# A graph attention layer on eight cores: four blocks of 256 rows, masks as the stationary operand, and GpSimd making every low half

### What does this kernel compute?

```python
def reference(x, adj, W, a):          # x 8192x128 f32, adj 8192x8192 int32 (0/1), about 0.4% ones
    h = x @ W
    a_src, a_dst = a[:128, 0], a[128:, 0]
    e = leaky_relu((h @ a_src)[:, None] + (h @ a_dst)[None, :], 0.2)
    valid = (adj > 0) & (h.sum(axis=1) != 0)[None, :]
    att = where(valid, softmax(where(valid, e, -1e9), axis=1), 0.0)
    L, top = valid.sum(axis=1), att.max(axis=1)
    attention = where(att >= 1e-4, att, 0.0) * L[:, None]
    attention = where((top > 1e-4)[:, None], attention, 0.0)
    y = elu(h + attention @ h)
    return layernorm(x + y, axis=-1)
```

### What was edited?

There are four blocks of 256 rows, and a unit is 8 chunks, so a block has 8 units. A mask byte is now read in one fp8 format (fp8e5) with the branch in one bit. The masks become the stationary operand: a matmul takes 128 rows of a chunk as weights and moves 256 columns, the high and low bf16 halves of the scaled features side by side, into a bank per 128 rows, so that the transposes and copies behind the main pass fall away. The branch test is made on ScalarE for a pair of blocks at once (512 wide); VectorE makes no such test, and ScalarE no product. One VectorE operation makes both products of 4 chunks, and one GpSimd operation their low halves. Both cuts become one AND in place and one AND of a constant. The order and the places of the row chain move as below.

```diff
-BLOCKS = (384, 384, 256)
+BLOCKS = (256, 256, 256, 256)
...
-CH = 4
+CH = 8
...
+PAIR = 2 * BLK
+QUAD = 4
+NQ = NC // QUAD
...
-PRODUCTS_ON_ACT = (0, 4, 8)
-PRODUCTS_FIRST = 11
-LEAD_0 = 4
-LEAD = 6
-AT_SUMS_ROWS, AT_ROWS_1, AT_ROWS_2 = 10, 12, 13
-AT_COPY_SUMS, AT_LOG, AT_THRESHOLD = 13, 13, 14
-DVE_TESTS = 1
...
+PRODUCTS_FIRST = 6
+PRODUCTS_PER_UNIT = 2
+LOW_ON_POOL = tuple(p for p in range(NQ) if p >= 0)
+
+MASKS_0 = (1, 2, 3, 4, 5, 8, 9, 10)
+
+UP_HALVES_FIRST = 3
+UP_HALVES_0 = (4, 5, 6, 7, 8, 9, 10, 11)
+UP_HALVES_1 = (12, 13, 14, 15, 16, 16, 16, 16)
+AT_SUMS, AT_ROWS, AT_LOG, AT_THRESHOLD = 5, 6, 6, 6
+AT_SUM_ACC, AT_ELU, AT_ADD, AT_NORM, AT_OUT = 0, 1, 2, 3, 4
...
-UPPER = 0x40
-LOWER = 0x38
+LOWER = 0x08
...
-            return C[n][:, g, :]
+            return C_pair[n // 2][:, g * CH:(g + 1) * CH, n % 2 * BLK:(n % 2 + 1) * BLK]
+
+        def masks_until(n, g):
+
+            if n < 0:
+                return NG
+            if n == 0:
+                return NG + (MASKS_0[g] if g >= 0 else 0)
+            return min(STEPS, masks_until(n - 1, NG - 1) + g + 1)
...
+                for side in range(2):
                     for c in range(CH):
-                        last = nc.tensor.matmul(stat[c * SM:(c + 1) * SM, 0:BLOCKS[n]], weights[:, g * CH + c, :],
-                                                chunk(masks_of(k), k, c).bitcast(reading),
-                                                start=(g == 0 and reading is fp8),
-                                                stop=(g == NG - 1 and reading is fp8e5),
-                                                tile_position=(0, c * SM))
+                        source = V[:, k % NV, c, :] if side == 0 else masks_of(k)[:, c, :]
+                        at = c % 4 * SM
+                        last = nc.tensor.matmul(stat[at:at + SM, 0:BLK],
+                                                WS[:, g * CH + c, side * SM:(side + 1) * SM],
+                                                source.bitcast(fp8e5),
...
-            def main(n, g):
+            def main(n, g, t):
                 m = n * NG + g
-                if n == 0:
-                    pe.wait_ge(low_made, g + 1)
-                pe.wait_ge(t_done, m + 1)
-                for side, (acc, masks, weights) in enumerate(((accA, T1, WB_parts), (accC, T2, WD_parts))):
-                    if side == 1 and g == AT_THRESHOLD and n + 1 < NB:
-                        threshold(n + 1)
-                    if g == 0:
-
-                        wait(pe, acc_copied, 2 * n - 1 + side)
-                        if n == 0:
-                            pe.wait_ge(s_copied, 1)
-                    for c in range(CH):
-                        for part in (HIGH, LOW):
-                            last = nc.tensor.matmul(
-                                acc[:, 0:BLOCKS[n]], weights[:, g * CH + c, :, part],
-                                chunk(masks[:, m % RT, :], m, c).bitcast(fp8),
-                                start=(g == 0 and c == 0 and part == HIGH),
-                                stop=(g == NG - 1 and c == CH - 1 and part == LOW))
-                    if g == NG - 1 and side == 0:
-                        last.then_inc(accA_done, 1)
+                j = n * TB + t
+                if t == 0:
+                    if n == 0:
+
+                        until = (g + 1) * CH // QUAD
+                        wait(pe, low_dve, lows_before(until, False))
+                        wait(pe, low_pool, lows_before(until, True))
+                    pe.wait_ge(cut_lower, m + 1)
+                if g == 0:
+                    if t == 0:
+
+                        pe.wait_ge(zl_ready, n + 1)
+                    wait(pe, acc_summed, j - 3)
+                for c in range(CH):
+                    for side, masks in ((B_SIDE, masks_of(m)), (D_SIDE, T2[:, m % RT])):
+                        first = g == 0 and c == 0 and side == B_SIDE
+                        last = nc.tensor.matmul(acc_of(j)[:, side * 2 * F:(side + 1) * 2 * F],
+                                                masks[:, c, t * P:(t + 1) * P].bitcast(fp8e5),
+                                                moving[:, g * CH + c, side, :],
+                                                start=first, stop=(g == NG - 1 and c == CH - 1),
+                                                skip_group_check=True)
                 last.then_inc(main_done, 1)
-
-            def to_rows(k):
-                tiles = [slice(t * P, (t + 1) * P) for t in range(TILES[k])]
-                pe.wait_ge(acc_copied, 2 * k + 1)
-                for tile in tiles:
-                    last = nc.tensor.transpose(trA[:, tile], accS[0][:, tile], id_sb[:])
-                last.then_inc(trA_done, 1)
-                pe.wait_ge(acc_copied, 2 * k + 2)
-                for tile in tiles:
-                    last = nc.tensor.transpose(trC[:, tile], accS[1][:, tile], id_sb[:])
-                last.then_inc(tr_done, 1)
...
+            sums_to_rows(0)
+            threshold(0)
             for n in range(NB):
                 for g in range(NG):
-                    main(n, g)
+                    main(n, g, 0)
+                    if g == AT_ROWS and n + 1 < NB:
+                        sums_to_rows(n + 1)
+                    main(n, g, 1)
                     for p in products_in(n, g):
-                        if p + 2 < NG:
+                        if p + 2 < NQ:
                             group_h(p + 2)
-                    for k in stats_in(n, g):
+                    for k in masks_in(n, g):
                         stats(k)
-                    if g == 0 and n > 0:
-                        to_rows(n - 1)
-                    if g == AT_SUMS_ROWS and n + 1 < NB:
-                        sums_to_rows(n + 1)
-            to_rows(NB - 1)
-
+                    if g == AT_THRESHOLD and n + 1 < NB:
+                        threshold(n + 1)
...
+            def test_upper(half):
+
+                pair, chunks = half // (2 * NG), range(half % (2 * NG) * CH // 2, (half % (2 * NG) + 1) * CH // 2)
+                if half == 0:
+                    act.wait_ge(s_made, 1)
+                if pair == 0 and half % 2 == 0:
+                    act.wait_ge(sdz_copied, half // 2 + 1)
+                if half == 2 * NG:
+                    act.wait_ge(s_made, 2)
+                if pair == 1:
+
+                    act.wait_ge(h_ready, half - 2 * NG + 1)
+                for c in chunks:
+                    last = nc.scalar.activation(C_pair[pair][:, c, :].bitcast(fp8), s_bank[:], ACT.Relu, scale=BIG,
+                                                bias=dbig[:, c:c + 1], saturate=False)
                 last.then_inc(upper_ready, 1)
...
+                    if n < 2:
+                        test_upper_until(2 * NG + (UP_HALVES_0, UP_HALVES_1)[n][g])
+                    if n + 1 < NB and g == AT_SUMS:
                         copy_sums(n + 1)
...
+            def products(p):
+                dve.wait_ge(h_ready, p + 1)
+                cols = slice(p * QUAD, (p + 1) * QUAD)
+                h4 = h_banks[p % 2][:].rearrange("p (c f) -> p c f", f=F).unsqueeze(2).to_broadcast([P, QUAD, 2, F])
+                factor = DB[:, :, cols].rearrange("p s c -> p c s").unsqueeze(3).to_broadcast([P, QUAD, 2, F])
+                vec.tensor_tensor(WBD[:, cols], h4, factor, ALU.mult).then_inc(products_made, 1)
+
+            def lows(p):
+                dve.wait_ge(products_made, p + 1)
+                cols = slice(p * QUAD, (p + 1) * QUAD)
+                vec.tensor_tensor(halves[:, cols, :, :, LOW], WBD[:, cols], halves[:, cols, :, :, HIGH],
+                                  ALU.subtract).then_inc(low_dve, 1)
 
             def cut_masks(n, g):
                 m = n * NG + g
                 dve.wait_ge(above_ready, m + 1)
-
-                wait(dve, main_done, m + 1 - RT)
-                for T, branch in ((T1, UPPER), (T2, LOWER)):
-                    last = vec.scalar_tensor_tensor(words(used(T[:, m % RT, :], m)), words(masks_of(m)), branch * WORD,
-                                                    words(used(above[:, m % NA, :], m)), ALU.bitwise_and, ALU.bitwise_and)
-                last.then_inc(t_done, 1)
+                vec.tensor_tensor(words(masks_of(m)), words(masks_of(m)), words(above[:, m % NA]), ALU.bitwise_and
+                                  ).then_inc(cut_both, 1)
+
+                wait(dve, main_done, (m + 1 - RT) * TB)
+                dve.wait_ge(cut_both, m + 1)
+                vec.tensor_scalar(words(T2[:, m % RT]), words(masks_of(m)), LOWER * WORD, None, ALU.bitwise_and
+                                  ).then_inc(cut_lower, 1)
...
+            def sum_acc(j):
+                n, t = j // TB, j % TB
+                dve.wait_ge(main_done, ((n + 1) * NG - 1) * TB + t + 1)
+
+                wait(dve, y_made, j - 1)
+                vec.tensor_reduce(accS[:, j % TB], acc_of(j)[:].rearrange("p (s f h) -> p s f h", s=2, h=2), AX.X,
```

(216 more changed lines are left out.)

483 lines of the change are left out of this document (152 added, 331 removed).

### What does the profiler show before the change?

How to read it: one execution, slowest core, us unless ns; L and a number is a source line. 1 busy time by engine, 2 the same in 40 slices (tenths; PEclk the granted TensorE clock), 3 DMA queues, 4 the chain that set the end, 5 groups by cost and what they waited for, 6 DMA issues and landing times.

```text
span 240.9 us, 4101 instructions; the slowest of 8 cores (235.4 to 240.9 us)
## 1 busy us (share of the span) xinstructions
PE 192.7 (80%) x1448; PEld 126.0 (52%) x1448; DVE 176.4 (73%) x408; ACT 173.0 (72%) x400; POOL 61.8 (26%) x58
## 2 busy tenths in 40 slices
PE   0697672974787469875699999998999999899980
PEld 0687652633654125542245455554555667688860
DVE  0133289999999899999999887389897531866424
ACT  2079909897660799997899198899995736799610
POOL 6000010599996004555300000002120100212101
PEclk9999887596575757999799999999999999999996
DMA  2999959866578878434478644624602000001000
GB/s 73 286 316 317 332 189 297 271 253 205 198 254 241 252 232 319 137 133 140 139 269 322 208 144 156 242 95 143 199 4 60 9 0 0 3 0 35 22 0 23
DMA packets 10804, 39.25 MB, mean 163 GB/s; under 512 B 1184, under 2 KB 3616, under 8 KB 10784
## 3 DMA queue, kind: packets, MB, share of 16 engines
q1 hardware_dynamic: 10784, 39.00, 49.1%
HBM read 38.47 MB, written 0.52 MB: 162 GB/s over the span
## 4 chain that ended last, share of the span: by engine, by line
PE 42%; DVE 24%; DMA 17%; issue 9%; ACT 4%; SPq 3%; DVEq 0%; POOLq 0%; POOL 0%
PE accA L430 19%; PE accC L430 18%; DMA adj<-adj 8%; DMA xT_all<-xT 8%; DVE V L606 6%; DVE T L723 4%; ACT above L510 3%; DVE C L625 3%; PE stat L388 3%; DVE WB L714 2%; DVE WD L715 2%; DVE C L636 2%; SPq L304 2%; DVE E L786 1%; SPq L301 1%
## 5 line engine op out<-in xcount | busy, mean ns | idle before, releaser
L510 ACT ACTIVATE above<-thr,dbig 128x384 fp8e4<-128x384 f32 (+1 forms) x192 | 88.3, 649 | 8.2 <-PE thr L411 5.3
L430 PE MATMUL accA<-T,WB 128*128 128x384 fp8e4 (+1 forms) x384 | 65.8, 316 | 4.4 <-DVE T L723 4.2
L430 PE MATMUL accC<-T,WD 128*128 128x384 fp8e4 (+1 forms) x384 | 65.0, 313 | 0.0
L430 PEld LDWEIGHTS accA<-T,WB 128*128 128x128 bf16 x384 | 35.9, 99 | 27.7 <-issue 10.7
L430 PEld LDWEIGHTS accC<-T,WD 128*128 128x128 bf16 x384 | 38.2, 100 | 19.3 <-issue 2.2
L606 DVE TENSOR_SCALAR V<-adj 128x1536 uint8<-128x1536 int32 (+1 forms) x48 | 46.2, 962 | 0.6 <-DMA adj<-adj 0.6
L723 DVE SCALAR_TENSOR_TENSOR T<-C,above 128x384 uint32<-128x384 uint32 x64 | 33.8, 570 | 10.0 <-ACT above L510 7.0
L871 POOL TENSOR_TENSOR WB<-WB 128x512 bf16<-128x512 f32 x16 | 24.8, 1549 | 35.8 <-DVE WD L715 26.1
L498 ACT ACTIVATE C<-accA,dbig 128x384 fp8e4<-128x384 f32 x64 | 30.8, 713 | 0.0
L636 DVE SCALAR_TENSOR_TENSOR C<-C,V 128x384 uint32<-128x384 uint32 x32 | 29.3, 916 | 0.0
L388 PE MATMUL stat<-C,WE 128*32 128x384 fp8e4 (+1 forms) x256 | 20.3, 425 | 8.8 <-DVE C L636 8.8
(11 more groups left out here) (118 smaller groups left out, 170.2 us busy)
## 6 DMA issues: line engine op xcount, KB each, us to landing
adj<-adj SPq DMA_DIRECT2D x32, 768.0 KB, 5.4
adj<-adj SPq DMA_DIRECT2D x16, 512.0 KB, 3.8
xT_all<-xT SPq DMA_DIRECT2D x8, 512.0 KB, 12.5
E<-x SPq DMA_DIRECT2D x2, 192.0 KB, 11.8
out<-E SPq DMA_DIRECT2D x2, 192.0 KB, 2.6
E<-x SPq DMA_DIRECT2D x1, 128.0 KB, 2.1
out<-E SPq DMA_DIRECT2D x1, 128.0 KB, 1.8
E<-WT SPq DMA_DIRECT2D x1, 64.0 KB, 1.9
```

What stands on the lines that cost most here:

```text
L430: last = nc.tensor.matmul(acc[:, 0:BLOCKS[n]], weights[:, g * CH + c, :, part], chunk(masks[:, m % RT, :], m, c).bitcast(fp8), start=(g == ...
L510: last = nc.scalar.activation(chunk(above[:, m % NA, :], m, c).bitcast(fp8), thr[n % 2][:, 0:BLOCKS[n]], ACT.Relu, scale=-BIG, bias=dbig[: ...
```

### How fast was the old version?

| what | value |
| --- | --- |
| time, median of 3 runs (lowest to highest) | 242.15 us (241.99 to 243.96) |
| span of the profiled execution, slowest core | 240.9 us |
| cores of the profiled execution | 235.4 to 240.9 us |
| PE, matmuls | 192.7 us busy (80%) |
| DVE | 176.4 us (73%) |
| ACT | 173.0 us (72%) |
| POOL | 61.8 us (26%) |
| chain that ended last | PE 42%, DVE 24%, DMA 17%, issue 9%, ACT 4% |

### What was predicted before the run?

VectorE waiting for GpSimd was to bound the front, ScalarE's tests and row chain blocks 0 and 1, TensorE with its waits block 2: 82 + 52 + 44 + 39 + 28 + 7 = 252 us; predicted 251, 236 to 264.

### Faster or slower?

Slower: a run takes 20.5% more time than it did.

The kernel takes 292.39 us (median of 4 runs, 291.32 to 293.04) where it took 242.34 us beside it: 1.205 times the time, with a 95% interval of 1.199 to 1.211. The profiled execution has a span of 289.9 us on its slowest core (286.0 to 289.9 over the cores). Busy are now PE for 208.4 us (72%), DVE 163.4 us (56%), ACT 177.6 us (61%), POOL 54.7 us (19%): VectorE has less to do, TensorE and ScalarE slightly more, and each of them stands idle for longer. In some executions, whatever the kernel, the cores of a die show a lower granted clock and the time is longer (the kernel before took 249 to 259 us with cores at 0.80 to 0.83), and the medians here are of the others.

What follows compares the result with a forecast made beforehand.

Steps and rivals of the forecast that it cites:

- TensorE gains nothing in the main pass: Main pass: 8 matmuls of 256 columns take 0.87 us, a unit of 32 3.5, all 1,024 112 us, as before.
- The main pass starts at 82 us: Front: 8 units of 256 rows precede it; VectorE expected to wait for GpSimd's subtraction of about 2.8 us; start 82 us.
- In block 0 ScalarE is the limit, 43 us and 9 of chain: Block 0: ScalarE's threshold and branch tests take 43 us against TensorE's 31; with the row chain's waits 52 us.
- The row chain stops ScalarE for 5 and 4 us, TensorE for 4.4 and 3, in each block: ScalarE waits 5 us for cut, main matmuls and sums behind unit 5, 4 us for mantissa in unit 6; TensorE idles.
- The other side: small hindrance, start at 72 us, waits filled: Faster case (chance 0.27): VectorE and GpSimd hardly hinder each other, start 72 us, branch tests fill ScalarE's waits; sum 229 us.

### Why was the prediction wrong?

The main cause of the measured 50 us is the order of the row chain, and the second is the front. With the next block's sums finished two units earlier in every block, and not one operation less, the kernel took 267.2 us in place of 292.4; with the front of the kernel before put back as well it took 253.0 us. These two are 39 of the 50 us. ScalarE's waits for the sums show the same: 18.0 us in the kernel before, 34.3 in the changed one, 15.0 with the sums earlier. The low halves on GpSimd, which the change's title names, are a smaller cost: leaving them out took 12.7 us off, and making them on VectorE 4.3 us.

The prediction said slower, 251 us with a range of 236 to 264. The direction and the mechanism of the row chain were right; the time lies 41 us above, outside the range. The chain is not what the prediction missed: it gave it 9 us in each of blocks 0 and 1 and 7.5 in block 2, some 25 us, and finishing the sums earlier gave 25.2 back, with part of the waits left. It missed the front's own edits and VectorE's unit in block 0. The sum was start 82, blocks 52, 44, 39 and 28, end 7, together 252 us; the trace has 93.6, then 64.3, 48.1, 45.2, 31.7, and 7.1.

- *TensorE gains nothing in the main pass.* Right: 32 matmuls take 3.6 us at full rate, 112 ns each. With masks as the stationary operand the weight loads stay hidden as before.
- *The main pass starts at 82 us.* Wrong by 11.6 us, and this is the first step that failed. It was costed from VectorE and GpSimd alone; the front's own edits were not costed at all. The four constants, 193 KB, went to ScalarE's queue beside the large loads, and the last landed at 15.1 us, where before TensorE started at 5.2. The table matmuls, separated from the features, moved 4 columns and not 131 and took 27.1 us. With both put back the first cut came at 78.3 us: without this the start would have been better than predicted.
- *In block 0 ScalarE is the limit, 43 us and 9 of chain.* Wrong by 12.3 us, the second step. The prediction let GpSimd hinder VectorE ahead of the main pass and left it out inside block 0, where ten of the sixteen products and subtractions are made. There the unit was 7.6 us of VectorE, not 5.3 of ScalarE: products 2.35, adjacency 1.9 (alone 1.1), combination 2.3 (alone 0.7), cuts 1.0. Five such units make 11 of the 12 us. Behind them came the chain: ScalarE stood still for 17.6 us until the sums were made.
- *The row chain stops ScalarE for 5 and 4 us, TensorE for 4.4 and 3, in each block.* The mechanism was right; blocks 1 and 2 still took 4.1 and 6.2 us more than forecast. ScalarE waited 5.6 and 5.9 us in block 1, 11.1 and 6.5 in block 2. TensorE's own waits were as forecast, 4.7 and 2.7 us at the ends of both block 1 and block 2, but it came back from them at half rate. In block 2 unit 7 took 5.0 us for its matmuls and not 3.6, and unit 6 took 6.2. With 0.55 us for the sums of a unit, where the forecast 31 us of TensorE for a block leave 0.4, this makes most of the 6.2 us that block 2 took too long. Block 3, counted from its first cut, is 3.7 us longer because TensorE was then still 3.4 us behind in block 2; its own 256 matmuls ran at full rate, in 28.3 us.
- *The other side: small hindrance, start at 72 us, waits filled.* It did not happen. The hindrance was there, and even with the low halves left out the kernel took 279.7 us and its main pass began at 87.9.

How the half rate looks in TensorE's timeline of the kernel after: two matmuls of a unit that follows a wait of 1.0 us, and two after one of 4.7 us (start, duration; the spacing of the starts counts).

```profile
186.53 0.27 PE L371 MATMUL acc<-WBD,T 128*128 128x256 bf16 x1
186.64 0.27 PE L371 MATMUL acc<-WBD,C 128*128 128x256 bf16 x1
...
195.49 0.42 PE L371 MATMUL acc<-WBD,T 128*128 128x256 bf16 x1
195.70 0.42 PE L371 MATMUL acc<-WBD,C 128*128 128x256 bf16 x1
```

Starts are 0.11 us apart before the wait and 0.21 behind it, for its first 13 matmuls. The granted clock of the stretch from 190 to 206 us is 0.86 of full, a mixture of its two levels, 2.4 and 1.2 GHz. The Trainium skill, "TensorE: Matmul & The Clock Gate", Part 1, calls the lower level the default that activity releases. In this stretch the trace agrees: the half rate stands behind a wait, and the full rate comes back while the engine works. In the front of the same kernel it does not: 27 us of matmuls of 4 columns, back to back, ran at half rate to the end.

The mechanism by which 25 us hang on an order is this. The sums of block n+1 need all its masks; the last are made in unit 5 of block n, behind that unit's cut. TensorE sums them behind the unit's matmuls, ScalarE copies the sums, and only then tests unit 6. So ScalarE can't run ahead, and everything that it would have done beside TensorE's 3.6 us comes after them. The kernel before had 6 units of 4 chunks as a lead (24 chunks), the changed one 2 of 8 (16).

What stays open: the last 11 us above the kernel before. The unit of 7.6 us in block 0 is a candidate, but the kernel before also made its low halves on GpSimd, and its own gain without them wasn't measured. Nor was it measured how much of the front's 15 us the late constants cost and how much the narrow matmuls. An estimate from the rows: with the constants in time the table matmuls began at 9.6 us; narrow ones, at 27.1 us in all, would have ended at 36.7 and not at 30.3, so some 6 of the 15 us would be theirs.

### What carries over to other kernels?

When a redesign makes blocks smaller and units larger, count the lead of each cross-engine chain in units again: an engine that must wait inside a unit for another engine's result of the same unit loses its run-ahead, and here this cost half of the 50 us without an operation more. Cost the edits at the front like those in the loop, small loads and narrow matmuls too. And work that one engine does "beside" another is only free if the trace shows both at their lone durations at the same time.

### What did the hardware show?

GpSimd's subtraction and VectorE's combination of two SBUF operands hardly overlap. The timelines of the kernel after, VectorE and then GpSimd:

```profile
98.83 2.38 DVE L525 SCALAR_TENSOR_TENSOR C<-C,V 128x512 uint32<-128x512 uint32 x1
```

```profile
95.93 4.73 POOL L763 TENSOR_TENSOR WBD<-WBD 128x1024 bf16<-128x1024 f32 x2 [14.86 <-DVE WBD L594]
```

GpSimd's pair ends at 100.66 us, VectorE's operation at 101.2, about its lone 0.6 to 0.7 us later. The operation that turns the adjacency into bytes reads one SBUF operand and was lengthened too, to 2.0 us from 1.2. The product, which reads PSUM, took its 1.21 us with GpSimd at work or not. The Trainium skill, "SBUF — State Buffer", "Who interferes with whom", describes the pair of ports that the two engines share as an exclusive lock, for which a VectorE instruction with two SBUF inputs contends: the one that comes second "fully blocks". The trace agrees for the combination.

The fp32 matmuls of 4 columns ran at 212 ns for an entry from the first to the last. In TensorE's timeline of the kernel after there are 128 entries for the 64 matmuls, and behind them 16 entries of 128 columns:

```profile
18.08 27.30 PE L300 MATMUL acc<-wa_sb,xT_all 128*128 128x4 f32 x128
45.24 3.76 PE L311 MATMUL acc<-W_sb,xT_all 128*128 128x128 f32 x16
```

In that of the kernel before, six entries at a time, start to start took 1.45 us at first and 0.67 us later:

```profile
8.39 1.65 PE L360 MATMUL s<-W_wide,xT_all 128*128 128x131 f32 x6 [2.57 <-DMA xT_all<-xT]
9.84 1.51 PE L360 MATMUL thr<-W_wide,xT_all 128*128 128x131 f32 x6
...
14.50 0.83 PE L360 MATMUL s<-W_wide,xT_all 128*128 128x131 f32 x6
15.17 0.83 PE L360 MATMUL thr<-W_wide,xT_all 128*128 128x131 f32 x6
```

That is 242 ns for an entry of 131 columns, then 112. With 132 columns put back in the changed kernel it was 3.88 / 32 = 121 ns at the end of the pass, and the same 16 entries of 128 columns behind it took 1.95 us and not 3.76. So a narrow entry is not the slower one as such, 212 against 242 ns at half rate: TensorE began both kernels at half rate, came to full rate among the wide matmuls, and was still at half rate behind 27 us of narrow ones. The factor is near the two between the clock's levels, but the granted clock is listed as full in all these stretches, also where one and the same instruction took 242 ns. So the profile does not show that the clock is the cause, nor do the runs show what kept the engine at half rate.
